# Splitting the row maxima ahead of their transpose, and sending them in one transfer

**Profile.** How to read it: one execution, slowest core, us unless ns; L and a number is a source line. 1 busy time by engine, 2 the same in 40 slices (tenths; PEclk the granted TensorE clock), 3 DMA queues, 4 the chain that set the end, 5 groups by cost and what they waited for, 6 DMA issues and landing times.

```text
span 2260.4 us, 60487 instructions
## 1 busy us (share of the span) xinstructions
PE 2031.3 (90%) x16562; PEld 1439.2 (64%) x16562; DVE 1679.5 (74%) x5864; ACT 1359.5 (60%) x2625; POOL 1326.8 (59%) x2187
## 2 busy tenths in 40 slices
PE   2789998999989999999989999999999999999986
PEld 2446666666666666666667666666666666666655
DVE  5578787877777787777777778777777778777751
ACT  0356665666666566666656666565666656666663
POOL 2246665556666565665656666565566655566553
PEclk6799999999999999999999999999999999999998
DMA  3233333223333223333322333332233332233310
GB/s 94 71 92 93 93 106 95 82 72 99 84 104 102 79 79 89 92 95 104 97 73 77 91 93 106 100 90 74 83 93 94 106 93 83 68 92 94 94 40 27
DMA packets 196073, 197.22 MB, mean 87 GB/s; under 512 B 49818, under 2 KB 170778, under 8 KB 195610
## 3 DMA queue, kind: packets, MB, share of 16 engines
q1 hardware_dynamic: 177236, 174.24, 26.9%
q0 software_dynamic: 6144, 16.79, 2.8%
q10 hardware_dynamic: 12288, 1.60, 0.4%
HBM read 37.85 MB, written 17.83 MB: 25 GB/s over the span
## 4 chain that ended last, share of the span: by engine, by line
PE 73%; DVE 6%; issue 6%; DMA 5%; SPq 3%; ACT 3%; ACTq 3%; POOL 1%; DVEq 0%; POOLq 0%
PE pv_bank L867 12%; PE st_bank L826 11%; PE ffn_bank L935 11%; PE acc_bank L955 10%; PE s_bank L849 10%; PE front_bank L884 6%; PE front_bank L894 4%; PE acc_bank L908 3%; ACTq L493 2%; DMA q_aug<-parts 2%; SPq L312 2%; PE ffn_bank L908 2%; PE front_bank L875 2%; DMA q_aug<-m_parts 2%; DVE s_bank L583 1%
## 5 line engine op out<-in xcount | busy, mean ns | idle before, releaser
L583 DVE CUSTOM_DVE_ANT_0 s_bank<-s_bank,mask 128x512 f32<-128x512 f32 (+3 forms) x2048 | 964.2, 510 | 240.3 <-PE s_bank L849 237.0
L505 ACT ACTIVATE prob<-st_bank 128x512 f32<-128x512 f32 x1280 | 737.0, 598 | 478.5 <-PE st_bank L826 323.6
L415 POOL TENSOR_SCALAR_AFFINE_SELECT prob<-prob 128x256 f32<-128x256 f32 (+1 forms) x1280 | 463.4, 371 | 637.1 <-ACT prob L505 629.6
L849 PE MATMUL s_bank<-k_aug,q_aug 102*128 102x512 bf16 (+3 forms) x2048 | 498.2, 305 | 69.9 <-DVE row_max L583 67.3
L826 PE MATMUL st_bank<-q_aug,k_aug 112*128 112x128 bf16 (+3 forms) x3584 | 512.1, 248 | 52.2 <-issue 22.0
L826 PEld LDWEIGHTS st_bank<-q_aug,k_aug 112*128 112x128 bf16 (+1 forms) x3584 | 243.2, 99 | 257.9 <-ACT prob L505 109.7
L428 POOL TENSOR_TENSOR h_lo<-h_full,h_hi 128x512 fp32r<-128x512 f32 x256 | 328.2, 1282 | 124.6 <-ACT h_hi L561 121.7
L867 PE MATMUL pv_bank<-prob,v_aug 128*32 128x512 f32 (+3 forms) x4096 | 358.4, 445 | 0.2 <-POOL prob L415 0.2
L935 PE MATMUL ffn_bank<-x2T_hi,w1T 128*128 128x256 f32 x1024 | 286.4, 312 | 37.8 <-ACT h_full L557 18.9
L583 DVE DVE_READ_ACCUMULATOR2_ANT row_max<- 128x1 f32 x2048 | 283.4, 138 | 0.7
L849 PEld LDWEIGHTS s_bank<-k_aug,q_aug 102*128 102x128 bf16 x2048 | 184.0, 99 | 130.4 <-DVE row_max L583 94.5
(11 more groups left out here) (111 smaller groups left out, 2928.9 us busy)
## 6 DMA issues: line engine op xcount, KB each, us to landing
q_aug<-parts SPq DMA_DIRECT2D x384, 128.0 KB, 2.4
k_aug<-parts SPq DMA_DIRECT2D x384, 128.0 KB, 2.5
res<-emb SPq DMA_DIRECT2D x32, 512.0 KB, 4.7
yT<-y_raw SPq DMA_DIRECT2D x128, 128.0 KB
inv_denom<-inv_scratch SPq DMA_DIRECT2D x64, 256.0 KB
out<-res SPq DMA_DIRECT2D x32, 512.0 KB, 3.0
q_aug<-m_parts ACTq DMA_DIRECT2D x384, 4.0 KB, 1.8
emb<-table,ids POOLq DMA_INDIRECT x128
```

The source lines that it names most:

```text
L415: pool.affine_select(out=v, in_=v, compare_op=ALU.is_ge, fill=0.0, base=0, pattern=pat, channel_multiplier=-1).then_inc(zero_done, 1)
L505: act.activation(prob[:, m, :], st_bank[n % 2][:], ACT.Exp).then_inc(exp_done, 1)
L583: ins = dve.tensor_tensor_reduce(bank_cols, bank_cols, mask[:, T - w:T], 1.0, MASKED, ALU.add, ALU.max, row_max[:, g % 2, GH * h + qb:GH * ...
L849: ins = pe.matmul(s_bank[n % 2][:, col:col + w], q_aug[0:K_SCORES, bp, GH * g + h, qb * P:qb * P + P], k_aug[0:K_SCORES, bp, GH * g + h, 0 ...
```

**Starting point.**

- time, median of 3 runs: 2251.43 us (2250.68 to 2258.94)
- profiled execution: time, span: 2262.15 us, 2260.4 us
- TensorE matmul busy: 2031.3 us (90%)
- VectorE busy: 1679.5 us (74%)
- ScalarE busy: 1359.5 us (60%)
- GpSimd busy: 1326.8 us (59%)
- mean granted TensorE clock: 0.962 of full speed
- chain that ended last: PE 73%, DVE 6%, issue 6%, DMA 5%, SPq 3%, ACT 3%, ACTq 3%
- of it, issues of the maxima (ACTq L493), their DMA: 2%, 2%

**Reference program.**

```python
h = take(table, x)                              # 32 x 512 x 256
h = h + proj(attention(layernorm(h)))           # causal, ALiBi bias, softmax over keys
h = h + relu(layernorm(h) @ Wq1.T + b1) @ Wq2.T + b2   # Wq1, Wq2 ternary
```

**Patch.** VectorE now splits the maxima in their own layout (128 partitions x 16), from SBUF, into `m_cols`, two slots ahead of the transpose. One bf16 matmul against an identity turns all three parts into 48 rows of PSUM; ScalarE copies these into `m_parts` one slot after the matmul, and one slot after that it issues one transfer of 12 KB for the group in place of three of 4 KB. The transpose of the first group moves from slot 34 to slot 35. Who waits for what follows: `st_unit` waits for one transfer, the PSUM banks come free with ScalarE's copy, and the column buffer with the matmul.

```diff
@@ -114,7 +114,8 @@
 XT_SLOT = {0: 0, 2: 1}
 V_SLOT = {4: 0, 6: 1}
 QK_SLOT = {9: 0, 13: 1, 18: 2, 21: 3}
-MAX_SLOT = {5: 1, 15: 2, 25: 3, 34: 4}
+MAX_SLOT = {5: 1, 15: 2, 25: 3, 35: 4}
+SPLIT_LAG = -2
 PV_SLOT = {6: 0, 0: 1, 2: 2}
 PROJ_SLOT = {13: 0, 14: 1}
 X2T_SLOT = {18: 0, 19: 1}
@@ -200,8 +201,10 @@
         ident = sb("ident", [P, P], F32)
         mask = sb("mask", [P, T], BF16)
         row_max = sb("row_max", [P, 2, 16], F32)
-        m_parts = sb("m_parts", [16, 3, P], BF16)
-        m_rest = sb("m_rest", [16, P], F32)
+        m_cols = sb("m_cols", [P, 3, 16], BF16)
+        m_rest = sb("m_rest", [P, 16], F32)
+        m_parts = sb("m_parts", [48, P], BF16)
+        ident16 = sb("ident16", [P, P], BF16)
         stats = sb("stats", [P, 2, NT, 6], F32)
         mean_var = sb("mean_var", [P, 2, NT, 2], F32)
         rstd = sb("rstd", [P, 2, NT], F32)
@@ -253,7 +256,7 @@
         aug_in = [sem(f"aug_in{n}") for n in range(4)]
         v_mm, v_ev = sem("v_mm"), sem("v_ev")
         s_mm, s_max = sem("s_mm"), sem("s_max")
-        m_mm, m_step = sem("m_mm"), sem("m_step")
+        m_step, m_mm, m_ev = sem("m_step"), sem("m_mm"), sem("m_ev")
         m_in = [sem(f"m_in{g}") for g in range(GROUPS)]
         st_mm, exp_done, zero_done = sem("st_mm"), sem("exp_done"), sem("zero_done")
         pv_mm, y_ev = sem("pv_mm"), sem("y_ev")
@@ -384,7 +387,10 @@
             pool.memset(ones, 1.0).then_inc(const_ok, 1)
             pool.memset(mask[:], 0.0).then_inc(const_ok, 1)
             pool.memset(neg_half[:], -0.5).then_inc(const_ok, 1)
-            pool.wait_ge(const_ok, 4)
+            pool.memset(ident16[:], 0.0).then_inc(const_ok, 1)
+            pool.wait_ge(const_ok, 5)
+            pool.affine_select(out=ident16[:], in_=ident16[:], compare_op=ALU.not_equal, fill=1.0, base=0,
+                               pattern=[[-1, P]], channel_multiplier=1).then_inc(const_ok, 1)
             pool.affine_select(out=ident[:], in_=ident[:], compare_op=ALU.not_equal, fill=1.0, base=0,
                                pattern=[[-1, P]], channel_multiplier=1).then_inc(ident_ok, 1)
 
@@ -484,13 +490,17 @@
                 wait(act, mm, per, b, n + 1)
                 act.copy(dst, src).then_inc(done, 1)
 
+            def max_rows(b, g):
+
+                act.wait_ge(m_mm, upto(b, 4, g + 1))
+                wait(act, m_in[(g - 1) % 4], 16, b if g else b - 1, 16)
+                act.copy(m_parts[:], max_bank(g)[0:48, 0:P]).then_inc(m_ev, 1)
+
             def max_out(b, par, g):
-
-                wait_alone(act, m_step, 16, b, 4 * g + 4)
+                wait_alone(act, m_ev, 4, b, g + 1)
                 wait_alone(act, st_mm, 40, b - 2, 40)
-                for k in range(3):
-                    dst = q_aug[MAX_ROW + k:MAX_ROW + k + 1, par, GH * g:GH * g + GH, :]
-                    act.dma_start(dst.rearrange("p h t -> p (h t)"), m_parts[:, k, :]).then_inc(m_in[g], 16)
+                dst = q_aug[MAX_ROW:MAX_ROW + 3, par, GH * g:GH * g + GH, :]
+                act.dma_start(dst.rearrange("p h t -> p (h t)"), m_parts[:]).then_inc(m_in[g], 16)
 
             def exp_unit(b, n):
                 g, m = n // UNITS, n % UNITS
@@ -509,6 +519,11 @@
                     if present(t):
                         exp_unit(t, slot)
                     b = t + 1
+                    if slot - 1 in MAX_SLOT:
+                        g = MAX_SLOT[slot - 1]
+                        mb = t if g < 4 else t + 1
+                        if present(mb):
+                            max_rows(mb, g % 4)
                     if slot - 2 in MAX_SLOT:
                         g = MAX_SLOT[slot - 2]
                         mb, bp = (t, par) if g < 4 else (t + 1, 1 - par)
@@ -574,7 +589,7 @@
                     return
                 g, m = n // UNITS, n % UNITS
                 if m == 0:
-                    wait(dve, m_mm, 4, b if g >= 2 else b - 1, (g - 2) % 4 + 1)
+                    wait(dve, m_step, 16, b if g >= 2 else b - 1, 4 * ((g - 2) % 4) + 2)
                 wait_alone(dve, s_mm, 40, b, n + 1)
                 blocks = s_blocks(m)
                 for i, (h, qb, col) in enumerate(blocks):
@@ -606,20 +621,20 @@
 
             def max_split(b, g):
 
-                dve.wait_ge(m_mm, upto(b, 4, g + 1))
                 if g:
-                    dve.wait_ge(m_in[g - 1], upto(b, 48, 48))
+                    dve.wait_ge(m_mm, upto(b, 4, g))
                 else:
-                    wait(dve, m_in[3], 48, b - 1, 48)
-                src = max_bank(g)[0:16, 0:P]
-                dve.tensor_scalar(m_parts[:, 0, :], src, -1.0, None, ALU.mult).then_inc(m_step, 1)
+                    wait(dve, m_mm, 4, b - 1, 4)
+                dve.wait_ge(s_max, upto(b, 40, UNITS * g + UNITS))
+                src = row_max[:, g % 2, :]
+                dve.tensor_scalar(m_cols[:, 0, :], src, -1.0, None, ALU.mult).then_inc(m_step, 1)
                 dve.wait_ge(m_step, upto(b, 16, 4 * g + 1))
-                dve.scalar_tensor_tensor(out=m_rest[:], in0=src, scalar=-1.0, in1=m_parts[:, 0, :],
+                dve.scalar_tensor_tensor(out=m_rest[:], in0=src, scalar=-1.0, in1=m_cols[:, 0, :],
                                          op0=ALU.mult, op1=ALU.subtract).then_inc(m_step, 1)
                 dve.wait_ge(m_step, upto(b, 16, 4 * g + 2))
-                dve.tensor_copy(m_parts[:, 1, :], m_rest[:]).then_inc(m_step, 1)
+                dve.tensor_copy(m_cols[:, 1, :], m_rest[:]).then_inc(m_step, 1)
                 dve.wait_ge(m_step, upto(b, 16, 4 * g + 3))
-                dve.tensor_tensor(m_parts[:, 2, :], m_rest[:], m_parts[:, 1, :], ALU.subtract).then_inc(m_step, 1)
+                dve.tensor_tensor(m_cols[:, 2, :], m_rest[:], m_cols[:, 1, :], ALU.subtract).then_inc(m_step, 1)
 
             def y_reciprocal(b, c):
                 for g in (2 * c, 2 * c + 1):
@@ -650,8 +665,8 @@
                         r = res[:, 1 - par, 2 * n:2 * n + 2, :]
                         dve.tensor_tensor(r, proj_bank[n][:].rearrange("p (j c) -> p j c", c=C), r,
                                           ALU.add).then_inc(res_add, 1)
-                    if slot - 1 in MAX_SLOT:
-                        g = MAX_SLOT[slot - 1]
+                    if slot - SPLIT_LAG in MAX_SLOT:
+                        g = MAX_SLOT[slot - SPLIT_LAG]
                         mb = t if g < 4 else t + 1
                         if present(mb):
                             max_split(mb, g % 4)
@@ -689,7 +704,7 @@
                         wait(dve, emb_in, 64, t + 2, 64)
                         statistics(emb[:, par], 0, (2 * n, 2 * n + 1), t + 2, 4 * n)
 
-            dve.wait_ge(const_ok, 6)
+            dve.wait_ge(const_ok, 8)
 
             steps = [0]
 
@@ -774,7 +789,7 @@
             for k in range(3):
                 chunk(k, [raw_attn[:, 2 * k + i, P * c:P * c + P] for c in range(CC) for i in range(2)])
             chunk(3, [raw_proj[:, i, P * c:P * c + P] for c in range(CC) for i in range(2)])
-            pe.wait_ge(const_ok, 6)
+            pe.wait_ge(const_ok, 8)
             pe.wait_ge(w_step, W_SUMMED)
             pe.matmul(acc_bank[:, 0:2], ones, w_sum[:], start=True, stop=True).then_inc(w_mm, 1)
             pe.wait_ge(w_step, W_TERNARY[0])
@@ -807,13 +822,13 @@
                 elif kind == "v":
                     pe.wait_ge(v_ev, upto(b, 2, n + 1))
                 else:
-                    pe.wait_ge(m_step, upto(b, 16, 4 * (n % 4) + 2))
+                    pe.wait_ge(m_ev, upto(b, 4, n % 4 + 1))
 
             def st_unit(b, par, n):
 
                 g, m = n // UNITS, n % UNITS
                 if m == 0:
-                    pe.wait_ge(m_in[g], upto(b, 48, 48))
+                    pe.wait_ge(m_in[g], upto(b, 16, 16))
                 if n >= 2:
                     pe.wait_ge(exp_done, upto(b, 40, n - 1))
                 else:
@@ -899,7 +914,7 @@
                 if n == 0:
                     pe.wait_ge(y_nrm, upto(b, 2, 2))
                     wait(pe, out_add, 2, b - 1, 2)
-                    wait(pe, m_step, 16, b + 1, 4 * 1 + 2)
+                    wait(pe, m_ev, 4, b + 1, 1 + 1)
                 else:
                     wait(pe, f1_relu, 16, b - 1, 16)
                 for j in range(2):
@@ -914,7 +929,7 @@
                 if n == 0:
                     pe.wait_ge(res_add, upto(b, 2, 2))
                 else:
-                    wait(pe, m_step, 16, b + 1, 4 * 2 + 2)
+                    wait(pe, m_ev, 4, b + 1, 2 + 1)
                     pe.wait_ge(res_add, upto(b, 2, 1))
                 for c in range(CC):
                     for j in range(2):
@@ -989,8 +1004,9 @@
                             else:
                                 wait(pe, res_add, 2, t - 1, 1)
                             g %= 4
-                            pe.wait_ge(s_max, upto(mb, 40, UNITS * g + UNITS))
-                            pe.transpose(max_bank(g)[0:16, 0:P], row_max[:, g % 2, :], ident[:]).then_inc(m_mm, 1)
```

(3 more changed lines are left out.)

**Outcome.** Run time went up by 6.4%.

The changed kernel takes 2399.02 us (median; 2390.02 to 2401.12) against 2251.18 us before: a ratio of 1.064, 95% interval 1.0605 to 1.0676. It is 6.4% slower, 148 us, where 2.2% faster was forecast.

A forecast was written before the change was run, and what follows sets the result against it. TensorE was taken to set the time, its matmuls busy for 90% of the span. 2251 - 38 - 13 + 5 gave about 2205 us, with a little from VectorE 2202 us; range 2175 to 2235 us.

The forecast's parts named there:

- VectorE loses four small operations that read PSUM for four that read SBUF, earlier: VectorE's small operations: where VectorE is on the chain behind the output projection, the exchange may give a few us.
- The stop ahead of the group at slot 10: TensorE waiting for row maxima, slots 7 to 10: one issue saves about 1.2 us per sequence, 38 us.
- ScalarE's stand behind three issues at slot 27: Amid feed-forward matmuls, ScalarE stands 1.56 us, TensorE awaits its relu: gain 0.4 us per sequence, 13 us.
- ScalarE's copies: 128 added copies on ScalarE, mostly where it idles anyway: charged 5 us.
- the strongest danger: Copies falling into ScalarE's dense feed-forward slots cost 77 us against 38 won, giving 2290 us; slower had chance 0.04.

**Why the prediction was wrong.**

The main cause of the slower time: VectorE's splits of two groups were put at the heads of slots 23 and 33, in front of row maxima that TensorE's next scores wait for, in a form that GpSimd's work stretches. These splits took 2.67 and 1.86 us, and TensorE stood idle behind them for 1.39 and 1.42 us on average, in every one of 26 sequences. Put into the kernel before with nothing else, the same four operations at these two places cost 101 us (ratio 1.0421), some two thirds of the 148 us. Either cure in the changed kernel takes most of the loss away: with the two splits back at slots 25 and 35, where they still took 2.20 and 2.08 us, it took 2276.46 us, 0.5% above the kernel before, and with the splits left in place but reading PSUM 2281.23 us, 0.8% above.

**"VectorE loses four small operations that read PSUM for four that read SBUF, earlier ... may give a few us."** This is the step that failed; it has the wrong sign. The prediction gave the new split a small gain without a price for its operations, and never asked what stands behind it at its new place. Where nothing is in the way the new split is shorter: 0.80 us for group 1 against 1.35 before. But the mean of all four groups went from 1.46 to 1.69 us, because the two operations that had read PSUM, at 0.25 to 0.28 us without exception, now read SBUF and took up to 1.18 and 1.22 us, ending when a GpSimd operation ended. The Trainium skill, "SBUF — State Buffer", section "Who interferes with whom", says that a VectorE instruction with two SBUF inputs contends with a GpSimd instruction that reads SBUF, that a copy or a tensor_scalar in a two-port mode does too, and that one with at most one SBUF input outside those modes does not. The traces agree: the four operations fed from PSUM took 162 to 177 ns in the very slots where the SBUF form reached 1224 ns. The slow cast of the old split (214 ns at best, 393 in the median, 1244 at worst) was in the trace of the kernel before, and should have warned me.

What such an operation costs is its length less the slack at its place. At slot 23 of the kernel before, TensorE needs the maxima soon: the slot behind it is 0.49 us long and holds next to no other matmuls, and the same holds of the slot behind slot 33. Added at slot 26, the same four operations cost 0.03 us per sequence; added at slot 35, though, 1.27 us, and why was not found.

**The stop ahead of the group at slot 10 was priced at 38 us.** The stop did go (40.3 us of idle time to 5.2), but the stretch of slots 7 to 12 shortened by 0.45 us per sequence, 14 us. The term was mis-sized by a factor of nearly three, for two reasons. The 40.3 us added the idle time of the weight loads to that of the matmuls; the matmuls alone waited 16.3 us for these transfers in the kernel before, and that for all four groups. And the stop was taken to come once per sequence, from a chain of waits that passed through the three issues. At slot 10 the matmuls waited more than 0.3 us in only two of the 26 sequences (1.94 and 2.12 us); in the very sequence whose chain was read it was 0.15 us, because TensorE had other matmuls to do while ScalarE issued:

```profile
1032.54 0.39 PE L826 MATMUL st_bank<-q_aug,k_aug 112*128 112x128 bf16 x2 [0.15 <-DMA q_aug<-m_parts]
```

ScalarE did save the 1.2 us of the two issues at slot 7 in each sequence, but 0.89 us of it came back at slot 9.

**ScalarE's stand behind three issues at slot 27 was priced at 13 us.** It is worth more: with one transfer of 4 KB in place of three as the only change, and so two of the three rows left out, slots 25 to 29 shorten by 1.02 us, 33 us. In the changed kernel the split at slot 23 hides this. That one change alone took 2225.48 us, a ratio of 0.9859: the mechanism was right, and worth 30 us net where I had 51, since 0.77 us per sequence were lost again in other slots. A transfer of all three rows may gain less; that was not tried alone.

**ScalarE's copies were charged 5 us, and named as the strongest danger, with 2290 us.** They are not where the time went. The stretches of slots 5 to 7 and 15 to 17, each with one copy, grew by 0.20 and 0.16 us, 12 us in all, but the second grew at slot 15, ahead of its copy, and slot 16, where ScalarE copies, is as long as before. What grew there is a term that the prediction did not have: the transposing matmul, now of 48 columns in bf16. TensorE before, and then after the change:

```profile
1041.77 0.38 PE L849 MATMUL s_bank<-k_aug,q_aug 102*128 102x512 bf16 x1
1041.99 0.27 PE L993 MATMUL acc_bank<-ident,row_max 128*16 128x128 f32 x1
1042.10 0.39 PE L826 MATMUL st_bank<-q_aug,k_aug 112*128 112x128 bf16 x3
```

```profile
1029.21 0.38 PE L864 MATMUL s_bank<-k_aug,q_aug 102*128 102x512 bf16 x1
1029.52 0.24 PE L1008 MATMUL acc_bank<-ident,m_cols 128*48 128x128 bf16 x1
1029.69 0.40 PE L841 MATMUL st_bank<-q_aug,k_aug 112*128 112x128 bf16 x3
```

From the start of the matmul ahead of it to the start of the one behind it are 0.48 us in place of 0.33, in the median of 26 sequences, for group 1 as for group 2. Why the new form holds TensorE longer was not tried.

**What was not foreseen: a stop that moved.** With group 2's split gone from slot 16, TensorE waits 0.2 to 0.4 us for the maxima at slot 18 in place of 1.7 to 1.9; it reaches slot 20 sooner and waits there for the second layer norm's transposed input, whose time is set by the transfers of the query parts. The stretch of slots 17 to 20 is no shorter (8.15 to 8.08 us), but its idle time now lies nearly all in one piece (1.2 to 4.5 us, 2.4 in the median), and the granted clock falls to half behind it: slots 20 to 23 take 7.12 us in place of 5.90, 39 us in all. Giving TensorE 1.8 us of repeated matmuls in that stop kept the clock at full speed there and took the kernel with moved splits from 0.5% above the kernel before to 0.7% below. So some 1.2%, 27 us of the gain that was expected, went here. Most of what came back lay behind the stop, 1.08 us per sequence in slots 20 to 23; another 0.56 us lay in slots 17 to 20, and that part the clock does not explain, for it stood at 0.99 to 1.00 there with and without the added work.

The parts agree with the whole: 3.48 us per sequence for the two splits (the gain at slot 27 already taken off), 1.22 us behind the longer stop, at the lower clock, 0.55 us in the other stretches, less 0.52 us gained at slots 7 to 12 and 17 to 20, are 4.73 us, which for 32 sequences would be 151 us. Of the 0.55 us, 0.36 lie in slots 5 to 7 and 15 to 17; the rest was not taken apart.

**What to carry to other kernels.**

Before an operation is moved earlier on an engine that has time to spare on average, look at what stands right behind it there, and at the slack of that place: operations of 2 us at two such places cost 4% here, and the same four, at one other place, nothing. A chain of waits that passes through a transfer does not say how long an engine stood idle for it; look at the idle time of the matmuls there, in more than one repetition. A small operation should be costed with its operands' memory and its neighbour on GpSimd, from the minimum and the maximum of such operations in the trace and not from its element count. And a stop that is merely moved next to another can cost more than the two did apart, if the granted clock falls behind the longer one.

**What the runs showed of the hardware.**

- VectorE operations on 128x16 elements took 0.16 to 0.18 us with their tile input in PSUM. With it in SBUF they took 0.16 us at the least and up to 1.22 us beside a GpSimd instruction; two of the long ones ended within 0.04 us of that instruction (1047.33 and 1047.30, 1066.20 and 1066.16 us).
- More work made the kernel faster: 16 more short matmuls (eight repeats of two) per sequence in a stop of TensorE saved 1.2% (ratios 0.993 and 1.0052). The granted clock behind the stop was 1.00 with them, and 0.76 without them, in the sequences read.
- One issue of a 12 KB transfer over 48 source partitions took 0.73 us of ScalarE's queue, against 0.61 us for each of three of 4 KB (medians).
- A transposing matmul of 48 bf16 columns held TensorE for 0.48 us from the start of its neighbour ahead to the start of the one behind, one of 16 f32 columns for 0.33 us (medians).
